# DLRM tower on one core: layer two of a tile issued among the next tile's products, feature transposes three tables later, nine tables picked and seventeen gathered

## The chip, the cores and the metric

The kernel runs on one core of a Trainium2 chip. The metric is the device time of one execution in microseconds (us). A profile is one execution; its span runs from the first to the last recorded instruction, and the execution's own time is a little longer than its span. Engines: PE is TensorE (PEld its weight loads), DVE is VectorE, ACT is ScalarE, POOL is GpSimd, SP issues DMAs.

## The reference

For a batch of 512, one row is looked up in each of 26 tables (six of 1000 rows, eleven of 1250, eight of 12500, one of 125000; all 128 wide, fp32). With the dense row that makes 27 features. All 351 pairwise dot products, followed by the dense row, go through three layers:

```
e = jnp.stack([tbl_0[ids[:, 0]], ..., tbl_25[ids[:, 25]]], axis=1)
T = jnp.concatenate([dense[:, None, :], embs], axis=1)
Z = jnp.einsum('bnd,bmd->bnm', T, T);  z = Z[:, iu0, iu1]
h = jnp.concatenate([z, r_dense], axis=1)
h = jnp.maximum(h @ W_top1 + b_top1, 0.0)      # 479 -> 512
h = jnp.maximum(h @ W_top2 + b_top2, 0.0)      # 512 -> 256
y = h @ W_top3                                 # 256 -> 1
```

## The kernel before, in words

The batch is cut into T = 4 tiles of 128. The smallest tables are "picked": the whole table is loaded, split into a high and a low fp32r part (`table_hi` by ACT, `table_lo` by DVE), and multiplied by one-hot matrices made from the ids, for all four tiles at once. A table of 1000 rows is 8 chunks of 125 rows, one of 1250 rows is 10 chunks; each chunk takes two matmuls on PE (high and low). DVE makes all one-hots of a table but the last (L541), ACT makes the last (L665, L668) and copies the picked feature out of PSUM into `feat` (L643). Seven tables are picked before the change: one of 1250 rows and six of 1000.

The other tables are "gathered": POOL issues one indirect DMA per table and tile (L363), which brings 128 rows of 512 bytes into `rows`, a double buffer by tile. Nothing but POOL's own pace and the release of that buffer (a tile's rows may be overwritten once the tile two earlier is transposed) holds the gathers back. Dense rows are loaded by SP.

A gathered feature stands batch-by-depth and has to be turned: PE transposes groups of four features into one half of `ps_t` (`turn`, L429), then ACT or DVE copies the group into `feat` (L372); `turner` says which of the two engines. `ps_t` is a ring of two; the transposes of the pair matrix (`turn_z`, L457) and of the first layer's output (`turn_h1`, L497) go through the same ring, in the order in which `steps` calls them. A use of the ring waits until the use two before it was copied out.

Per tile, `product` makes the dot products in four jobs (L446), which DVE and ACT copy into `gram` (L388); `blocks` transposes 32x32 blocks on DVE (`zb`, L590) and packs them (`zc`, L595); `turn_z` turns the pairs on PE; ACT and DVE split them into `z_hi` and `z_lo`; `l1` is layer one (dense part L472, pair part L481, relu on ACT L721); `turn_h1` and `l2` are layer two (L497, L510, then bias, relu and the product with the third layer's weights on DVE, L627 and L629). The dense part's operands `dense_hi` and `dense_lo` are made after a tile's second product job.

The order of all this on every engine is one function, `steps`, which each engine's program calls with its own version of each step; an engine works strictly in that order and waits on semaphores. The product jobs of a tile start when all its features stand in `feat`. In the last tile the last group of features is split in two, and layers one and two run in two halves.

Of the kernel before, what the change touches and what calls it, by code (L numbers as in the profile page):

```python
# [13 lines left out]
QUAD = 4  # L14
GROUP = 4
WARMING = 10
RAW = 3
TABLES = 3
RING = 12
# [11 lines left out]
def dlrm_tower(nc, dense, ids, ids_by_table, gathered_tables, picked_tables, table_of_slot,  # L31
               w1z, w1d, w2, b2, w3, out):
    B, D = dense.shape
    NG, NK = len(gathered_tables), len(picked_tables)
    NF = 1 + NG + NK
    NM = NF - 1
    T = B // P
# [4 lines left out]
    JOBS = TQ // JOB_QUADS  # L42
# [4 lines left out]
    TG = len(slots)  # L47
    W = 32

    def slots_of(t):  # L50
        return slots if t < T - 1 else slots[:-1] + [slots[-1][:-1], slots[-1][-1:]]

    def chunk_rows(j):
        first_m, end_m, fs = PAIR_CHUNKS[j]
        return (end_m - first_m) * fs
# [4 lines left out]
    with ExitStack() as ctx:  # L60
        def sb(name, shape, dt=F32):
            return ctx.enter_context(nc.sbuf_tensor(name, shape, dt))
# [4 lines left out]
        def sem(name):  # L67
            return ctx.enter_context(nc.semaphore(name))
# [23 lines left out]
        with ExitStack() as of_picks:  # L92
            def pick_sb(name, shape, dt=F32):
                return of_picks.enter_context(nc.sbuf_tensor(name, shape, dt))

            ids_bc = pick_sb("ids_bc", [P, RAW, B], I32)
            distance = pick_sb("distance", [P, B])
            table = pick_sb("table", [P, RAW, CMAX * D])
            table_hi = pick_sb("table_hi", [P, TABLES, CMAX * D], F32R)
# [5 lines left out]
        w1d_hi = sb("w1d_hi", [P, H1], F32R)  # L105
        w1d_lo = sb("w1d_lo", [P, H1], F32R)
        dense_hi = sb("dense_hi", [P, P], F32R)
        dense_lo = sb("dense_lo", [P, P], F32R)
# [10 lines left out]
        ids_in = [sem(f"ids_in_{n}") for n in range(2)]  # L119
        ids_bc_in = [sem(f"ids_bc_in_{n}") for n in range(RAW)]  # L120
        dense_in = [sem(f"dense_in_{n}") for n in range(2)]
        table_in = [sem(f"table_in_{n}") for n in range(RAW)]
        w1z_in = [sem(f"w1z_in_{n}") for n in range(2)]
# [25 lines left out]
        products_taken = [sem(f"products_taken_{n}") for n in range(2)]  # L149
# [6 lines left out]
        dense_lo_ready = sem("dense_lo_ready")  # L156
        l1_done = sem("l1_done")
        h1_ready = sem("h1_ready")
        h1_transposed = sem("h1_transposed")
        w1d_hi_ready = sem("w1d_hi_ready")  # L160
        w1d_lo_ready = sem("w1d_lo_ready")
# [34 lines left out]
        def table_loads(k):  # L196

            return sum(32 if splits[j][0] % 16 else 16 for j in range(k % RAW, k + 1, RAW))


        def z_parts(t):
            return [slice(0, CH)] if t < T - 1 else [slice(0, 2), slice(2, CH)]

        def h1_parts(t):
            return [slice(0, C1)] if t < T - 1 else [slice(0, C1 // 2), slice(C1 // 2, C1)]

        def h1_cols(part):
            return slice(part.start * P, part.stop * P)

        def ps_h1_of(t, n):  # L210
            cols = h1_cols(h1_parts(t)[n])
            return ps_h1[:, cols] if n == 0 else ps_g[:, 0, 0:cols.stop - cols.start]
# [4 lines left out]
        def chunk_of(j):  # L217
            if j == 0:
                return zb[:, PAIR_CHUNKS[0][0] - 1:PAIR_CHUNKS[0][1] - 1, :].rearrange("p m f -> p (m f)")
            return zc[:, j - 1, 0:chunk_rows(j)]  # L220
# [7 lines left out]

        def steps(pick, turn, product, blocks, turn_z, l1, turn_h1, l2):

            for k in range(NK):
                pick(k)
                if 0 < k <= TG:
                    turn(0, k - 1)
            for g in range(NK - 1, TG):
                turn(0, g)
            for t in range(T):
                more = t + 1 < T
                for n in range(JOBS):
                    product(t, n)  # L240
                    if n == JOBS - 2 and more:
                        turn(t + 1, 0)
                blocks(t)
                if more:
                    turn(t + 1, 1)
                turn_z(t)
                l1(t)
                if more:
                    turn(t + 1, 2)
                turn_h1(t)  # L250
                l2(t)
                if more:
                    for g in range(3, len(slots_of(t + 1))):
                        turn(t + 1, g)


        ring_uses = []
        steps(lambda k: None, lambda t, g: ring_uses.append(("features", t, g)), lambda t, n: None, lambda t: None,
              lambda t: ring_uses.extend(("z", t, n) for n in range(len(z_parts(t)))), lambda t: None,
              lambda t: ring_uses.extend(("h1", t, n) for n in range(len(h1_parts(t)))), lambda t: None)  # L260

        def ring(kind, t, n):
            return ring_uses.index((kind, t, n)) % 2

        def turner(t, g):

            return 1 if t == 0 else (1, 1, 0, 1, 0, 1)[g]

        def groups_turned(t, g, who):

            return len([u for u in ring_uses[:ring_uses.index(("features", t, g)) + 1]
                        if u[0] == "features" and turner(u[1], u[2]) == who])
# [5 lines left out]
        def wait_ring(eng, kind, t, n):  # L278

            at = ring_uses.index((kind, t, n))  # L280
            if at < 2:
                return
            before, bt, bn = ring_uses[at - 2]
            if before == "features":
                wait_turned(eng, bt, bn)
            elif before == "z":
                eng.wait_ge(z_lo_ready, bt + bn + 1)
            else:
                eng.wait_ge(h1t_lo_ready, bt + bn + 1)
# [5 lines left out]
        def _(sp):  # L295
            def load_ids(k):
                sp.dma_start(ids_bc[:, k % RAW, :], ids_by_table[k:k + 1, :].to_broadcast([P, B])).then_inc(ids_bc_in[k % RAW], 16)

# [93 lines left out]
        def _(pe):  # L392

            pe.wait_ge(ones_ready, 1)
            for _ in range(WARMING):
                pe.matmul(ps_h1[:, 0:P], ones[:], ones[:], start=True, stop=True)
# [52 lines left out]
                last.then_inc(products, 1)  # L449

            def turn_z(t):
                for n, part in enumerate(z_parts(t)):
                    pe.wait_ge(pairs_ready, t + n + 1)
                    wait_ring(pe, "z", t, n)
                    for j in range(part.start, part.stop):
                        at = (j - part.start) * P
                        last = pe.transpose(ps_t[0:chunk_rows(j), ring("z", t, n), at:at + P], chunk_of(j), ident[:])  # L457
                    last.then_inc(z_transposed, 1)

            def l1(t):  # L460
                if t > 0:
                    pe.wait_ge(h1_ready, t)
                else:
                    pe.wait_ge(w1d_lo_ready, 1)
                pe.wait_ge(dense_lo_ready, t + 1)
                parts = [(ps_h1_of(t, n), h1_cols(part)) for n, part in enumerate(h1_parts(t))]
                if len(parts) > 1:
                    for who in range(2):
                        pe.wait_ge(products_taken[who], (t + 1) * JOBS)
                for into, cols in parts:  # L470
                    for x, w in ((dense_hi, w1d_hi), (dense_hi, w1d_lo), (dense_lo, w1d_hi)):
                        pe.matmul(into, x[:], w[:, cols], start=(x is dense_hi and w is w1d_hi), stop=False)  # L472
                if t == 0:
                    pe.wait_ge(w1_lo_ready, 2)
                for ready, z, weights in ((z_hi_ready, z_hi, (w1z_hi, w1z_lo)), (z_lo_ready, z_lo, (w1z_hi,))):
                    for into, cols in parts:
                        for n, part in enumerate(z_parts(t)):
                            pe.wait_ge(ready, t + n + 1)
                            for j in range(part.start, part.stop):
                                for w in weights:  # L480
                                    last = pe.matmul(into, z[0:chunk_rows(j), j, :], w[0:chunk_rows(j), j, cols],  # L481
                                                     start=False, stop=(z is z_lo and j == CH - 1))
                        if z is z_lo:
                            last.then_inc(l1_done, 1)
# [15 lines left out]
            def l2(t):  # L500
# [12 lines left out]
                last.then_inc(l2_done, 1)  # L513

            steps(pick, turn, product, nothing, turn_z, l1, turn_h1, l2)

            pe.wait_ge(y_ready, T)
# [13 lines left out]
        def _(dve):  # L531
# [88 lines left out]
            def l2(t):  # L620
# [5 lines left out]
                if t < T - 1:  # L626
# [4 lines left out]
                                         accum_out=y[:, t:t + 1]).then_inc(y_ready, 1)  # L631

            steps(pick, turn, product, blocks, turn_z, l1, turn_h1, l2)

        @block.scalar
# [97 lines left out]
            act.copy(y_row[:], ps_h1[0:1, 0:B]).then_inc(y_row_ready, 1)  # L733


PICKED = 7


# [46 lines left out]
```

## Time and profile before

| | us |
|---|---|
| median of 3 runs (range) | 139.57 (138.52 to 139.98) |
| profiled execution, its own time | 139.76 |
| its span | 138.0 |
| picking phase, to the first product | 45.91 |
| tiles 0, 1, 2 (product start to product start) | 23.00, 23.05, 22.07 |
| tile 3, to the end of the span | 23.97 |
| PE busy over the span | 107.5 (78%) |
| POOL busy over the span | 83.6 (61%) |

The tiles are bounded by the starts of their first product, read from the timeline of PE. The profiled execution is within the range of the timed runs and 0.19 us above their median. Busy shares are averages over two quite different stages, so each stage is read by itself.

### The profile page before, as it was taken

Reading aid. Unit: us, or ns where it says so; the run is one execution under the profiler, and the core shown is the slowest. Engines: PE = TensorE matmul, PEld = TensorE weight load, DVE = VectorE, ACT = ScalarE, POOL = GpSimd, SP = SyncE. Lnnn points to the kernel's source line nnn. Section 1 sums busy time; section 2 is a strip of 40 time slices with the busy share of each in tenths; the row PEclk is TensorE's granted clock in tenths of the full one; section 3 lists DMA queues with packets and bytes.
Section 4 is the critical chain, followed back from the end, with each engine's and each line's share of the span. In section 5 each row is a group of like instructions: output and inputs, shape, how many; then the busy total and the mean of one; then the engine's idle time right before and its main releaser. Section 6 shows DMA issues by size and latency. Waiting matters only on the chain.

```text
span 138.0 us, 1801 instructions
## 1 busy us (share of the span) xinstructions
PE 107.5 (78%) x633; PEld 92.1 (67%) x633; DVE 72.6 (53%) x145; ACT 62.2 (45%) x101; POOL 83.6 (61%) x88
## 2 busy tenths in 40 slices
PE   6689993499999697497599389659919659965991
PEld 6558882478686696375599257659917549965960
DVE  5499879065985457554525730554382541367021
ACT  3073895259999368133216510224641341332041
POOL 7388888777878877787778777877787600000000
PEclk9986999869999999779999977999999996896899
DMA  2999999998211222222122212221222100000000
GB/s 68 264 267 288 293 268 333 260 289 270 59 40 38 57 62 59 57 57 53 42 57 61 53 43 57 57 56 39 62 57 57 42 15 0 0 0 0 5 0 1
DMA packets 7050, 13.06 MB, mean 95 GB/s; under 512 B 2265, under 2 KB 3545, under 8 KB 7042
## 3 DMA queue, kind: packets, MB, share of 16 engines
q1 hardware_dynamic: 4066, 7.91, 20.6%
q0 software_dynamic: 2432, 4.99, 13.5%
q10 hardware_dynamic: 544, 0.05, 0.4%
q8 instruction: 5, 0.08, 0.3%
q14 instruction: 3, 0.02, 0.1%
HBM read 12.94 MB, written 0.00 MB: 94 GB/s over the span
## 4 chain that ended last, share of the span: by engine, by line
PE 49%; POOL 14%; ACT 11%; DVE 10%; DMA 8%; issue 6%; DVEq 0%; ACTq 0%
PE ps_g L446 23%; POOL rows L363 14%; PE ps_h L481 9%; DVE zb L590 5%; PE ps_h L510 5%; DMA rows<-tbl,ids_sb 5%; DMA ids_sb<-ids 4%; PE ps_t L457 3%; PE ps_h L472 2%; ACT feat L643 2%; PE ps_t L497 2%; PE ps_t L429 2%; ACT feat L372 2%; ACT h L721 2%; DVE zc L595 2%
## 5 line engine op out<-in xcount | busy, mean ns | idle before, releaser
L363 POOL DMA_INDIRECT rows<-tbl,ids_sb x76 | 80.9, 1064 | 25.1 <-issue 22.9
L446 PE MATMUL ps_g<-feat 128*128 128x104 f32 x256 | 31.5, 284 | 4.8 <-DVE feat L372 2.8
L446 PEld LDWEIGHTS ps_g<-feat 128*128 128x128 f32 x256 | 30.7, 201 | 5.8 <-ACT feat L372 4.2
L415 PE MATMUL ps_g<-onehot,table_hi 125*128 125x512 f32 x58 | 23.8, 435 | 1.8 <-ACT table_hi L653 1.8
L388 DVE COPY gram<-ps_g 27x208 f32<-27x208 f32 x32 | 12.0, 376 | 21.1 <-PE ps_g L446 20.9
L415 PE MATMUL ps_g<-onehot,table_lo 125*128 125x512 f32 x58 | 23.0, 424 | 0.0
L541 DVE TENSOR_SCALAR onehot<-ids_bc,row_ids 125x512 fp32r<-125x512 int32 x51 | 20.9, 480 | 2.5 <-DMA ids_bc<-ids_by_table 2.5
L372 ACT COPY feat<-ps_t 128x512 f32<-128x512 f32 (+1 forms) x15 | 15.3, 1023 | 11.9 <-PE ps_t L429 11.7
L388 ACT COPY gram<-ps_g 27x208 f32<-27x208 f32 x32 | 10.3, 322 | 21.4 <-PE ps_g L446 21.2
L429 PE MATMUL ps_t<-ident,rows 128*128 128x128 f32 x80 | 11.9, 275 | 5.1 <-DMA rows<-tbl,ids_sb 4.2
L415 PEld LDWEIGHTS ps_g<-onehot,table_hi 125*128 125x128 f32 x58 | 11.7, 205 | 5.1 <-ACT table_hi L653 2.5
L429 PEld LDWEIGHTS ps_t<-ident,rows 128*128 128x128 f32 x80 | 9.4, 143 | 6.9 <-DMA rows<-tbl,ids_sb 5.1
L415 PEld LDWEIGHTS ps_g<-onehot,table_lo 125*128 125x128 f32 x58 | 12.3, 211 | 2.6
L549 DVE TENSOR_TENSOR table_lo<-table,table_hi 125x1024 fp32r<-125x1024 f32 (+1 forms) x8 | 8.9, 1120 | 7.6 <-ACT table_hi L653 7.6
L372 DVE COPY feat<-ps_t 128x512 f32<-128x512 f32 (+1 forms) x6 | 5.9, 986 | 9.2 <-PE ps_t L429 9.2
L457 PE MATMUL ps_t<-ident,zb 128*128 128x128 f32 x4 | 1.6, 404 | 11.5 <-DVE zc L595 11.5
L653 ACT CAST table_hi<-table 125x1024 fp32r<-125x1024 f32 (+1 forms) x8 | 7.8, 979 | 4.5 <-DMA table<-tbl 4.5
L457 PEld LDWEIGHTS ps_t<-ident,zb 128*128 128x128 f32 x4 | 0.6, 162 | 12.3 <-DVE zc L595 12.3
L721 ACT ACTIVATE h<-ps_h 128x512 f32<-128x512 f32 (+1 forms) x4 | 2.2, 544 | 14.5 <-PE ps_h L481 14.5
L643 ACT COPY feat<-ps_g 128x512 f32<-128x512 f32 x7 | 7.7, 1101 | 0.0
L481 PE MATMUL ps_h<-w1z_hi,z_hi 128*128 128x512 f32 (+7 forms) x16 | 7.6, 480 | 0.0
L590 DVE STREAM_TRANSPOSE zb<-gram 128x832 f32<-128x832 f32 (+2 forms) x5 | 7.0, 1422 | 0.1
(74 smaller groups left out, 122.0 us busy)
## 6 DMA issues: line engine op xcount, KB each, us to landing
table<-tbl SPq DMA_DIRECT2D x6, 448.0 KB
ids_bc<-ids_by_table SPq DMA_DIRECT2D x7, 256.0 KB, 6.8
rows<-tbl,ids_sb POOLq DMA_INDIRECT x76, 2.6
w1z_sb<-w1z SPq DMA_DIRECT2D x2, 512.0 KB, 8.5
table<-tbl SPq DMA_DIRECT2D x2, 280.0 KB
w_sb<-w SPq DMA_DIRECT2D x1, 512.0 KB, 9.6
table<-tbl SPq DMA_DIRECT2D x6, 52.0 KB
rows<-dense SPq DMA_DIRECT2D x4, 64.0 KB, 6.5
```

What stands on the lines that cost most here:

```text
L363: pool.indirect_dma_start(out=rows[:, t % 2, s, :], out_offset=None, in_=gathered_tables[s - 1], in_offset=bass.IndirectOffsetOnAxis(ap=id ...
L372: copy(feat[:, t, :, ss[0]:ss[-1] + 1].rearrange("p b f -> p f b"), ps_t[:, ring("features", t, g), 0:len(ss) * P].rearrange("p (f b) -> p ...
L388: last = copy(dst, src)
L415: mm = pe.matmul(ps_g[:, k % 4, :], (table_hi, table_lo)[part][0:n, k % TABLES, i * D:(i + 1) * D], onehot[0:n, chunk(k, i) % RING, :], st ...
L429: last = pe.transpose(ps_t[:, ring("features", t, g), i * P:(i + 1) * P], rows[:, t % 2, s, :], ident[:])
L446: last = pe.matmul(ps_g[:, 2 * (n % 2) + q // BANK_QUADS, at:at + QROW], feat[:, t, b:b + QUAD, :].rearrange("p b f -> p (b f)"), feat[:, ...
L481: last = pe.matmul(into, z[0:chunk_rows(j), j, :], w[0:chunk_rows(j), j, cols], start=False, stop=(z is z_lo and j == CH - 1))
L541: dve.tensor_scalar(onehot[0:n, chunk(k, i) % RING, :], ids_bc[0:n, k % RAW, :], row_ids[c][0:n, i:i + 1], None, ALU.is_equal).then_inc(on ...
L549: dve.tensor_tensor(table_lo[0:n, k % TABLES, cols], table[0:n, k % RAW, cols], table_hi[0:n, k % TABLES, cols].bitcast(F32), ALU.subtract ...
L590: dve.transpose(zb[:, m0:m1, :], gram[:, :, m0:m1].rearrange("p q m -> p m q")).then_inc(zb_ready, 1)
L643: act.copy(feat[:, :, :, 1 + NG + k], ps_g[:, k % 4, :].rearrange("p (t b) -> p t b", t=T)).then_inc(picked_taken, 1)
L653: act.copy(table_hi[0:n, k % TABLES, cols], table[0:n, k % RAW, cols]).then_inc(first_hi_ready if first else hi_ready, 1)
```

## The change

Three things change. `PICKED` goes from 7 to 9: the picked tables are now three of 1250 rows and six of 1000, and 17 tables are gathered per tile, 68 in all where there were 76; a tile still has five groups to turn, the last of two features where it had four. In the picking phase a group of tile 0 is turned three tables after its old neighbour's place: after tables 3 to 7 (counted from 0) where it was after tables 1 to 5. And in the tiles, `turn_h1` of a tile now stands after the next tile's second product job and `l2` after that tile's last product job; the dense part of layer one moves ahead of the pair transposes; the next tile's groups are turned after product jobs 1 and 2, after `turn_z` and after `l1`, and the engines that copy them alternate in another order.

```diff
+TURN_AFTER = 3
@@ steps
             for k in range(NK):
                 pick(k)
-                if 0 < k <= TG:
-                    turn(0, k - 1)
-            for g in range(NK - 1, TG):
+                if 0 <= k - TURN_AFTER < TG:
+                    turn(0, k - TURN_AFTER)
+            for g in range(max(0, NK - TURN_AFTER), TG):
                 turn(0, g)
             for t in range(T):
                 more = t + 1 < T
-                for n in range(JOBS):
-                    product(t, n)
-                    if n == JOBS - 2 and more:
-                        turn(t + 1, 0)
-                blocks(t)
+                product(t, 0)
+                product(t, 1)
+                if t > 0:
+                    turn_h1(t - 1)
+                if more:
+                    turn(t + 1, 0)
+                product(t, 2)
                 if more:
                     turn(t + 1, 1)
+                product(t, 3)
+                blocks(t)
+                if t > 0:
+                    l2(t - 1)
                 turn_z(t)
-                l1(t)
                 if more:
                     turn(t + 1, 2)
-                turn_h1(t)
-                l2(t)
+                l1(t)
                 if more:
                     for g in range(3, len(slots_of(t + 1))):
                         turn(t + 1, g)
+            turn_h1(T - 1)
+            l2(T - 1)
@@ turner
-            return 1 if t == 0 else (1, 1, 0, 1, 0, 1)[g]
+            return 1 if t == 0 else (1, 0, 1, 0, 1, 0)[g]
@@ turn_z of PE: the dense part comes here from l1
+                pe.wait_ge(dense_lo_ready, t + 1)
+                if t == T - 1:
+                    for who in range(2):
+                        pe.wait_ge(products_taken[who], (t + 1) * JOBS - 1)
+                for n, part in enumerate(h1_parts(t)):
+                    for x, w in ((dense_hi, w1d_hi), (dense_hi, w1d_lo), (dense_lo, w1d_hi)):
+                        pe.matmul(ps_h1_of(t, n), x[:], w[:, h1_cols(part)], start=(x is dense_hi and w is w1d_hi), stop=False)
@@
-PICKED = 7
+PICKED = 9
```

On ACT, in the picking phase before, the copy of the first turned group (L372, from `ps_t`) stands between the copy of the first picked feature (L643, from `ps_g`) and the split of table 3 (L653):

```order
L653 CAST table_hi<-table 125x1024
L665 ACTIVATE distance<-ids_bc,row_ids 125x512
L668 ACTIVATE onehot<-distance 125x512
L643 COPY feat<-ps_g 128x512
L372 COPY feat<-ps_t 128x4x128
L653 CAST table_hi<-table 125x1024
```

In the changed kernel the same place on ACT (the lines moved by nine: L662 is the split, L652 the copy of a picked feature, L381 that of a turned group):

```order
L662 CAST table_hi<-table 125x1280
L674 ACTIVATE distance<-ids_bc,row_ids 125x512
L677 ACTIVATE onehot<-distance 125x512
L652 COPY feat<-ps_g 128x512
L662 CAST table_hi<-table 125x1024
L674 ACTIVATE distance<-ids_bc,row_ids 125x512
L677 ACTIVATE onehot<-distance 125x512
L652 COPY feat<-ps_g 128x512
L662 CAST table_hi<-table 125x1024
L674 ACTIVATE distance<-ids_bc,row_ids 125x512
L677 ACTIVATE onehot<-distance 125x512
L652 COPY feat<-ps_g 128x512
L381 COPY feat<-ps_t 128x4x128
```

Two more tables are split, and their features' predecessors copied, before ACT comes to the first group that PE has turned.

On PE, at the passage from tile 0 to tile 1 before, the end of layer two of tile 0 (L510) stands ahead of the last two groups of tile 1 and of its products (L446), and the pair transposes (L457) follow them directly:

```order
L510 MATMUL ps_h<-w_hi,h1t_lo 128x256 x4
L429 MATMUL ps_t<-ident,rows 128x128 x8
L446 MATMUL ps_g<-feat 128x104 x24
L429 MATMUL ps_t<-ident,rows 128x128 x4
L446 MATMUL ps_g<-feat 128x104 x8
L429 MATMUL ps_t<-ident,rows 128x128 x4
L457 MATMUL ps_t<-ident,zb 128x128
```

In the changed kernel the same passage on PE (L490 is the pair part of layer one, L455 the products, L506 the transposes of the first layer's output, L438 the turned groups, L519 layer two):

```order
L490 MATMUL ps_h<-w1z_hi,z_lo 128x512 x4
L438 MATMUL ps_t<-ident,rows 128x128 x6
L455 MATMUL ps_g<-feat 128x104 x16
L506 MATMUL ps_t<-ident,h 128x128 x4
L438 MATMUL ps_t<-ident,rows 128x128 x4
L455 MATMUL ps_g<-feat 128x104 x8
L438 MATMUL ps_t<-ident,rows 128x128 x4
L455 MATMUL ps_g<-feat 128x104 x8
L519 MATMUL ps_h<-w_hi,h1t_hi 128x256
```

Layer two of tile 0 now starts behind the last product of tile 1. What follows it on PE, down to the pair part of layer one of tile 1:

```order
L519 MATMUL ps_h<-w_hi,h1t_lo 128x256 x4
L471 MATMUL ps_h<-w1d_hi,dense_hi 128x512
L471 MATMUL ps_h<-w1d_lo,dense_hi 128x512
L471 MATMUL ps_h<-w1d_hi,dense_lo 128x512
L477 MATMUL ps_t<-ident,zb 128x128
L477 MATMUL ps_t<-ident,zc 110x128
L477 MATMUL ps_t<-ident,zc 119x128
L477 MATMUL ps_t<-ident,zc 100x128
L438 MATMUL ps_t<-ident,rows 128x128 x4
L490 MATMUL ps_h<-w1z_hi,z_hi 128x512
```

The dense part (L471) moved from behind the pair transposes (L477) to ahead of them, and a turned group stands where PE goes from the transposes to layer one.

## Rows read from the trace of the kernel before

**Rows 1.** Stretches by tile: busy time of PE, PEld, DVE, ACT, POOL, PEclk, DMA share, GB/s.

```profile
45.91:68.91 23.00, 17.57 (x120) 15.66 (x120) 12.35 (x23) 9.35 (x17) 17.52 (x19) 0.93 0.22 55
...
91.96:114.03 22.07, 16.45 (x119) 14.37 (x120) 9.69 (x20) 8.24 (x16) 13.41 (x15) 1.00 0.17 46
114.03:138.00 23.97, 18.25 (x120) 16.61 (x120) 7.66 (x20) 5.82 (x16) 0.00 (x0) 0.86 0.00 1
```

**Rows 2.** Timeline of PE, picking phase: start, length, line, operation, [idle before, releaser].

```profile
25.94 0.72 PE L429 MATMUL ps_t<-ident,rows 128*128 128x128 f32 x4 [3.95 <-DMA rows<-tbl,ids_sb]
26.35 0.74 PE L415 MATMUL ps_g<-onehot,table_hi 125*128 125x512 f32 x1
...
29.85 0.39 PE L415 MATMUL ps_g<-onehot,table_hi 125*128 125x512 f32 x1
...
36.22 0.65 PE L429 MATMUL ps_t<-ident,rows 128*128 128x128 f32 x4 [0.26 <-DMA rows<-tbl,ids_sb]
...
40.38 0.60 PE L429 MATMUL ps_t<-ident,rows 128*128 128x128 f32 x4
40.73 0.48 PE L415 MATMUL ps_g<-onehot,table_hi 125*128 125x512 f32 x1
...
44.27 0.39 PE L415 MATMUL ps_g<-onehot,table_lo 125*128 125x512 f32 x1
```

**Rows 3.** Timeline of DVE, picking phase, with the same columns.

```profile
5.51 3.72 DVE L541 TENSOR_SCALAR onehot<-ids_bc,row_ids 125x512 fp32r<-125x512 int32 x9 [2.50 <-DMA ids_bc<-ids_by_table]
...
28.71 1.23 DVE L549 TENSOR_TENSOR table_lo<-table,table_hi 125x1024 fp32r<-125x1024 f32 x1 [4.23 <-ACT table_hi L653]
...
34.41 1.23 DVE L549 TENSOR_TENSOR table_lo<-table,table_hi 125x1024 fp32r<-125x1024 f32 x1 [1.71 <-ACT table_hi L653]
```

**Rows 4.** Timeline of ACT, picking phase: two successive copies of turned groups.

```profile
32.34 1.11 ACT L372 COPY feat<-ps_t 128x512 f32<-128x512 f32 x1
...
36.91 1.15 ACT L372 COPY feat<-ps_t 128x512 f32<-128x512 f32 x1 [0.30 <-PE ps_t L429]
```

**Rows 5.** Timeline of POOL: the 3rd, 35th and 68th of 76 gathers.

```profile
8.87 2.75 POOL L363 DMA_INDIRECT rows<-tbl,ids_sb  x1 [0.30 <-issue]
...
57.38 0.94 POOL L363 DMA_INDIRECT rows<-tbl,ids_sb  x1 [0.30 <-issue]
...
98.71 0.94 POOL L363 DMA_INDIRECT rows<-tbl,ids_sb  x1 [0.30 <-issue]
```

**Rows 6.** View of the gathers' line: issue to landing of 76 gathers, us.

```profile
DMA to landing us min/median/max: 2.4/2.6/8.4
```

**Rows 7.** Groups by line on the page: all of DVE's one-hots; busy, mean ns.

```profile
L541 DVE TENSOR_SCALAR onehot<-ids_bc,row_ids 125x512 fp32r<-125x512 int32 x51 | 20.9, 480 | 2.5 <-DMA ids_bc<-ids_by_table 2.5
```

**Rows 8.** Chain that ended last, tiles 2 and 3: start, us, engine, tile, line.

```profile
90.68 0.94 DVE feat L372
...
91.96 5.58 PE ps_g L446 x48
...
97.97 1.78 PE ps_g L446 x16
...
102.99 0.66 PE ps_t L457 x4
...
104.37 3.07 PE ps_h L481 x12
...
111.80 1.04 ACT feat L372
...
114.03 9.01 PE ps_g L446 x64
...
125.86 1.12 PE ps_t L457 x4
...
128.26 1.25 PE ps_h L481 x8
```

**Rows 9.** A stretch of the picking phase, with the columns of rows 1.

```profile
30.00:33.00 3.00, 3.00 (x17) 2.47 (x16) 2.71 (x7) 2.87 (x4) 2.39 (x3) 1.00 1.09 346
```

More of the change, by code:

```diff
@@ L451, in turn_z @@
             def turn_z(t):
+                if t > 0:
+                    pe.wait_ge(h1_ready, t)
+                else:
+                    pe.wait_ge(w1d_lo_ready, 1)
+                pe.wait_ge(dense_lo_ready, t + 1)
[5 more added lines that the diff above has]
+                        pe.matmul(ps_h1_of(t, n), x[:], w[:, h1_cols(part)], start=(x is dense_hi and w is w1d_hi), stop=False)
                 for n, part in enumerate(z_parts(t)):
@@ L460, in l1 @@
             def l1(t):
[L461 to L465, printed above, removed]
-                parts = [(ps_h1_of(t, n), h1_cols(part)) for n, part in enumerate(h1_parts(t))]
[L467 to L472, printed above, removed]
+                parts = [(ps_h1_of(t, n), h1_cols(part)) for n, part in enumerate(h1_parts(t))]
                 if t == 0:
```

## The prediction, made before the changed kernel ran

> **What bounds the kernel now.** I read the stretches first, cut at the first product of each tile: the picking phase takes 45.91 us, tiles 0 and 2 take 23.00 and 22.07, and from tile 3's first product to the end it is 23.97 [rows 1]. PE is busy some 16.5 to 18 us of each tile, so a tile holds five to six us in which PE waits, and the clock granted differs (0.93, 1.00, 0.86). Then the chain of waits shows where PE waits. In tile 2 the last product ends at 97.97 + 1.78 = 99.75, and the pair transposes start at 102.99: 3.24 us for copying and transposing on DVE and ACT, with nothing to do on PE after one turned group [rows 8]. Layers one and two follow in series, then the last group's copy (90.68, 0.94) and 0.34 until the product at 91.96.
>
> In the picking phase the timeline of PE shows something else: PE stood for 3.95 us until 25.94, behind transposes whose gathered rows had not landed; picks that were ready stood behind them in PE's order. After it the matmuls ran at the lower of the two clock levels: eight starts from 26.35 to 29.85, 0.438 us each, against (44.27 - 40.73) / 15 = 0.236 at the higher one [rows 2].
>
> Last, POOL. From its 35th gather to the 68th it issues one each 41.33 / 33 = 1.25 us, whatever the others do; from the 3rd to the 35th, under the picks, 48.51 / 32 = 1.52 [rows 5]. So the picks cost POOL 32 x 1.25 = 40.1 against 48.5: 8.4 us. A tile's 17 gathers will take 21.3 us, more than the tiles I work out below. POOL is thus a second lane, and the later of the two lanes sets tile 3.
>
> **The change, part by part.** *Picks.* Two tables of 1250 rows are added, 20 matmuls each: 2 x 20 x 0.236 = +9.4 on PE. The later turning takes out the 3.95 wait, the half-clock stretch behind it (3.50 - 8 x 0.236 = 1.6), the other gather wait of 0.26, and half of the last group (a group costs 40.73 - 40.38 = 0.35, so 0.18) [rows 2]: -6.0. First product at 45.91 + 3.4 = 49.3, I take 49.4. What must hide: ACT needs 36.91 - 0.30 - 32.34 = 4.27 us for a table with a turned copy [rows 4], PE 16 x 0.236 + 0.35 = 4.13; five such tables could cost 0.7. DVE needs 34.41 - 1.71 - 28.71 = 3.99 for a table of 1000 rows, but for one of 1250 nine one-hots of 3.72 and a split of about 1.25 x 1.23 = 1.5, 5.2 against PE's 4.7; the ring of twelve one-hots lets it run ahead, so I take nothing and keep 1 us for the range [rows 3]. The added loads are 2 x (0.64 + 0.26) = 1.8 MB; the DMA engines are full (share 1.09) at 346 GB/s between 30 and 33 us [rows 9], so that is 5.2 us more of full queues. The last picked table comes ahead of the later weights in SP's order, so it lands near 35, and its picks start after 43: hidden. On SP each load waits for the one-hots of three tables earlier; those behind it are other loads with the same slack.
>
> *Tiles.* I sum the new chain from one first product to the next. 64 product matmuls: 64/48 x 5.58 = 7.44. Three groups of transposes between them (layer two's and two turned groups), 97.97 - 97.54 = 0.43 each: 1.3. The gap to the pair transposes: 3.24. These: 0.66. Splitting `z_hi`: 104.37 - 103.65 = 0.72. Twelve matmuls of 512 columns at the picks' pitch: 2.83 (the chain has 3.07 with the drain, for which the next group does not wait). One group 0.43, its copy on DVE 0.94, the start 0.34 [rows 2, 8]. Sum 17.9, against 22.07 to 23.05. Layer two costs nothing here as long as it fits the 3.24 gap: 12 matmuls of 256 columns at 1.25/8 = 0.156 are 1.9, the dense part 3 x 0.236 = 0.7, together 2.6. If that cover were gone, up to 2.6 would come back per tile. The turned group after the pair transposes lies in the 0.72 of `z_hi`. Queued behind layer two's new places: DVE adds the bias before `z_lo`, about 1 us, but `z_lo` waits for the transposes and `z_hi` anyway (0.66 + 0.72); ACT's `h1t_hi` stands ahead of one turned copy, which has a product job of 1.9 to finish in. The relu on ACT is ahead of the last, half-sized group; that group ends about with DVE's.
>
> Tile 0 has no layer two before it (-0.43) but a gap of 3.24 filled by 0.7 only; before, its clock was 0.93 and it took 0.93 longer than tile 2, which I keep: 18.4. At the end of tile 2 the last group of tile 3 is split in two and the ring makes it wait for the copy before: 114.03 - 111.80 = 2.23 against 91.96 - 90.68 = 1.28, so +0.95 [rows 8]. Compute lane for tile 3's first product: 49.4 + 18.4 + 17.9 + 17.9 + 0.95 = 104.5.
>
> *Gathers.* Eight fewer: the last is the 68th, which started at 98.71 before [rows 5]. The median landing is 2.6 after the issue [rows 6], and from the previous copy's end to the product the last single feature took 2.23 - 1.04 = 1.19 [rows 8]: 98.71 + 2.6 + 1.2 = 102.5, if POOL loses under the picks no more than before. It should lose more, since they last longer and DVE no longer idles 4.23 and 1.71 us in them [rows 3]. From below: nothing. From above: the loss in proportion to the one-hots, 51 before [rows 7] and 69 now, 8.4 x 18/51 = 3.0. The time rates (3.4 + 5.9 us more of busy DVE at 8.4 / 37) give 2.1, so I take 2: 104.5. Both lanes meet there; that the next tile's buffers come free does not matter, as transposes of tile 1 are done long before POOL's 52nd gather.
>
> What slows POOL is told by the rows only as a coincidence with the picks. The Trainium skill, page "SBUF — State Buffer", section "SBUF: two separate sides", says that GpSimd cannot write the descriptors of its own DMAs while DVE runs an operation in a two-port mode, fully, not by sharing. By that rule each of the 69 one-hots would stop POOL for its whole length. The trace agrees in part only: 51 one-hots are 20.9 us busy on DVE [rows 7], and POOL lost 8.4.
>
> *Tail.* From tile 3's first product it took 23.97 [rows 1]. Added: one group of transposes, 0.43. Moved into the gap: the dense part, 128.26 - (125.86 + 1.12) = 1.28. The pair transposes at the higher clock, 0.66 for 1.12, because PE is busy in the gap now: -0.46 [rows 8]. Layer two of tile 2 fits the gap, as above. I keep the slow products (9.01 for 7.44), since PE idles before them as before. Tail 22.7.
>
> Sum against the profiled execution: 104.5 + 22.7 = 127.2 of span for 138.0, and 1.76 around it: 128.9 for 139.76. The median lies 0.19 lower, so the forecast is **128.7 us**.
>
> **The rivals.** *The wait for gathers comes back in the picks* (0.15). With DVE and DMA busier, rows land later (the longest landing is 8.4 us [rows 6]) and a turned group blocks PE once more for about 3.95. For: the queues are full for 5 us longer. Against: the group that waited until 25.94 is now asked for near 31. Then 49.4 + 3.5, tile 3 at 108.0: 132.2.
>
> *Everything at the better bound* (0.17): the higher clock holds because gaps are short, POOL loses nothing more; tile 3 at 102.5, tail 22.7 - 1.57 = 21.1: 125.2.
>
> *The overlap does not do what it says* (0.05): layer two's matmuls or DVE's part of it stand in the way of the next tile's chain, and of the 4.2 saved per tile only half comes: three tiles x 2.1 = +6.3: 135.0. The waits in the new order speak against it.
>
> *POOL is stopped for the whole of each one-hot* (0.03), the way to a kernel slower than before. It happens under the picks on POOL; price 69 x 0.41 = 28.3 us lost instead of 8.4 (0.41 is 3.72/9 [rows 3]), so the last gather starts at 98.7 + 19.9 = 118.6, tile 3 at 122.4, end at 146.6. It decides from a loss of some 21.5 us on, where tile 3 starts at 115.6. Against it stands that POOL lost less than half of the one-hots' time before. This is the skill's rule above taken at its word.
>
> **How the numbers follow.** The forecast has 0.56, its own range is 127 to 130.5. The remaining 0.04 is for what I do not see. The range over cases runs from the better bound, 125.2, to the returned gather wait, 132.4; it leaves out the half overlap, the stopped POOL and half of the unseen. About 1% is what a measurement of this kernel can tell from no change; only the stopped POOL and part of the unseen reach that far: faster 0.93, same 0.03, slower 0.04.
>
> **What would show it.** The first product near 49.4 and no gather wait on PE above 0.5 us before it; tile starts 18 apart; layer two between the last product and the pair transposes, with PE idle there 1 us or less; 68 gathers with the last issued near 100.7; tile 3's first product near 104.5, released by the copy of a late group. A last gather after 103 or a first product after 52 would make the prediction wrong on the slow side; tile 3 before 102 on the other.

## The result and the profile after

The changed kernel takes 132.89 us (median of 4 runs, 132.29 to 134.25) against 139.35 of the kernel before in the same comparison: ratio 0.955, interval 0.946 to 0.965. Forecast was 128.7 with a range up to 132.4; the gain is real, but about six tenths of the 10.7 that were forecast. The profiled execution took 132.36 with a span of 130.6, so the same 1.76 lie around the span. Executions of one kernel differ by some per cent even on one chip (the changed kernel took 129.58 to 136.26 on the third chip of the experiments), and a start or a loss read from a profile belongs to that one execution.

The stretches by tile answer to [rows 1] (columns: busy time of PE, PEld, DVE, ACT, POOL, granted clock, DMA share, GB/s):

```profile
51.99:70.87 18.88, 15.21 (x102) 13.43 (x102) 10.59 (x19) 8.15 (x16) 14.34 (x15) 0.91 0.19 53
70.87:89.25 18.38, 15.76 (x118) 14.15 (x118) 10.08 (x20) 7.28 (x15) 13.84 (x15) 1.00 0.21 54
89.25:109.23 19.98, 16.26 (x117) 14.20 (x118) 10.57 (x21) 7.07 (x15) 13.35 (x14) 1.00 0.19 50
109.23:130.60 21.37, 17.57 (x136) 15.56 (x136) 9.21 (x24) 6.33 (x17) 0.00 (x0) 1.00 0.01 1
```

The first product of tile 0 comes at 51.99, 6.1 later than before; the three tiles are shorter by 4.1, 4.7 and 2.1, the tail by 2.6. Against the forecast the first product is 2.6 late, the tiles 0.5, 0.5 and 1.1 long, and the tail 1.3 short: 3.4 together, the whole difference of 132.36 from 128.9.

The timeline of PE, in the picks and at the end of tile 2, shows which waits these are (start, length, line, operation, [idle before, releaser]); the first two rows answer to the waits of [rows 2]:

```profile
36.78 0.66 PE L438 MATMUL ps_t<-ident,rows 128*128 128x128 f32 x4 [1.42 <-DMA rows<-tbl,ids_sb]
...
42.65 0.66 PE L438 MATMUL ps_t<-ident,rows 128*128 128x128 f32 x4 [1.57 <-DMA rows<-tbl,ids_sb]
...
82.99 0.33 PE L477 MATMUL ps_t<-ident,zb 128*128 128x128 f32 x1 [1.18 <-DVE zc L604]
...
106.98 0.33 PE L438 MATMUL ps_t<-ident,rows 128*128 128x128 f32 x1 [0.39 <-DMA rows<-tbl,ids_sb]
108.14 0.33 PE L438 MATMUL ps_t<-ident,rows 128*128 128x128 f32 x1 [0.82 <-DMA rows<-tbl,ids_sb]
```

Gathered rows are late three times: twice in the picks (3.0 us, now at the higher clock), and again at the very end of the gathers, 1.2 us before tile 3. Between tiles the new order does its work: PE waits 1.18 for the pairs where it waited 2.81 before.

One reason why they are late shows on POOL, beside what DVE does there (the 3rd, 6th, 7th, 11th, 12th, 35th and 68th gather, which answer to [rows 5], then DVE's runs of one-hots):

```profile
8.86 2.65 POOL L372 DMA_INDIRECT rows<-tbl,ids_sb  x1 [0.30 <-issue]
...
14.91 2.46 POOL L372 DMA_INDIRECT rows<-tbl,ids_sb  x1 [0.30 <-issue]
17.68 4.66 POOL L372 DMA_INDIRECT rows<-tbl,ids_sb  x1 [0.30 <-issue]
...
28.48 1.68 POOL L372 DMA_INDIRECT rows<-tbl,ids_sb  x1 [0.30 <-issue]
30.47 2.81 POOL L372 DMA_INDIRECT rows<-tbl,ids_sb  x1 [0.30 <-issue]
...
63.98 0.94 POOL L372 DMA_INDIRECT rows<-tbl,ids_sb  x1 [0.30 <-issue]
...
105.65 0.94 POOL L372 DMA_INDIRECT rows<-tbl,ids_sb  x1 [0.30 <-issue]
```

```profile
13.61 3.65 DVE L550 TENSOR_SCALAR onehot<-ids_bc,row_ids 125x512 fp32r<-125x512 int32 x9
...
18.58 3.65 DVE L550 TENSOR_SCALAR onehot<-ids_bc,row_ids 125x512 fp32r<-125x512 int32 x9
...
27.19 2.85 DVE L550 TENSOR_SCALAR onehot<-ids_bc,row_ids 125x512 fp32r<-125x512 int32 x7
...
31.10 2.06 DVE L550 TENSOR_SCALAR onehot<-ids_bc,row_ids 125x512 fp32r<-125x512 int32 x5
```

One gather lasts 4.66 us and ends at 22.34, 0.11 after nine one-hots in a row end at 22.23. Three more end 0.11 or 0.12 after a run of one-hots (17.37, 30.16 and 33.28, after 17.26, 30.04 and 33.16). Beyond the 0.94 of an undisturbed gather these four take 7.9 us; other gathers beside one-hots are held up for less (1.53 us for the one from 13.07). From the 3rd to the 35th gather POOL takes 55.12 where its free pace would take 32 x 1.252 = 40.1: it loses 15.1 us, not 8.4 as before and not the 10.4 of the forecast, whose upper bound was 11.4. From the 35th on almost nothing is lost (41.67 for 33 x 1.252 = 41.3). So the last gather starts at 105.65, not at 100.7. The other reason is the way from issue to landing: the longest takes 10.5 us, where it was 8.4 before [rows 6].

### The profile page after: what moved, and what is told of

It reads as the page before. It is cut to its first block, busy times and chain, and to the rows that moved or that the text cites. A ratio compares the mean times of both kernels' runs of the same rounds, so it can differ in the third digit from the quotient of the medians.

```text
span 130.6 us, 1905 instructions
## 1 busy us (share of the span) xinstructions
PE 109.6 (84%) x665; PEld 93.5 (72%) x665; DVE 83.6 (64%) x166; ACT 66.7 (51%) x108; POOL 83.0 (64%) x80
## 3 DMA queue, kind: packets, MB, share of 16 engines
q0 software_dynamic: 2176, 4.46, 12.8%
## 4 chain that ended last, share of the span: by engine, by line
POOL 35%; PE 30%; DMA 10%; issue 10%; ACT 7%; DVE 5%; POOLq 1%; DVEq 0%; ACTq 0%
POOL rows L372 35%; PE ps_g L455 16%; DMA rows<-tbl,ids_sb 7%; PE ps_h L490 4%; DMA ids_sb<-ids 4%; PE ps_t L438 3%; DVE zb L599 3%; ACT feat L652 2%; PE ps_g L424 1%; ACT w1z_hi L682 1%; PE ps_h L519 1%; PE ps_t L506 1%; DVE feat L381 1%; POOLq L61 1%; PE ps_t L477 1%
## 5 line engine op out<-in xcount | busy, mean ns | idle before, releaser
L372 POOL DMA_INDIRECT rows<-tbl,ids_sb x68 | 80.3, 1180 | 22.6 <-issue 19.8
L455 PE MATMUL ps_g<-feat 128*128 128x104 f32 x256 | 30.5, 274 | 4.2 <-DVE feat L381 3.1
L455 PEld LDWEIGHTS ps_g<-feat 128*128 128x128 f32 x256 | 29.4, 192 | 5.2 <-ACT feat L381 2.7
L424 PE MATMUL ps_g<-onehot,table_hi 125*128 125x512 f32 x78 | 30.7, 413 | 2.0 <-DVE onehot L550 1.9
L550 DVE TENSOR_SCALAR onehot<-ids_bc,row_ids 125x512 fp32r<-125x512 int32 x69 | 28.4, 480 | 4.3 <-DMA ids_bc<-ids_by_table 4.3
L424 PE MATMUL ps_g<-onehot,table_lo 125*128 125x512 f32 x78 | 29.7, 400 | 0.0
L397 DVE COPY gram<-ps_g 27x208 f32<-27x208 f32 x32 | 12.0, 376 | 15.7 <-PE ps_g L455 15.3
L397 ACT COPY gram<-ps_g 27x208 f32<-27x208 f32 x32 | 10.4, 324 | 21.9 <-PE ps_g L455 21.7
L424 PEld LDWEIGHTS ps_g<-onehot,table_hi 125*128 125x128 f32 x78 | 15.0, 194 | 5.7 <-ACT table_hi L662 2.8
L424 PEld LDWEIGHTS ps_g<-onehot,table_lo 125*128 125x128 f32 x78 | 15.3, 197 | 3.3
L438 PE MATMUL ps_t<-ident,rows 128*128 128x128 f32 x72 | 11.7, 284 | 4.4 <-DMA rows<-tbl,ids_sb 4.4
L381 ACT COPY feat<-ps_t 128x512 f32<-128x512 f32 (+2 forms) x14 | 13.4, 955 | 3.4 <-PE ps_t L438 3.3
L438 PEld LDWEIGHTS ps_t<-ident,rows 128*128 128x128 f32 x72 | 8.7, 144 | 6.7 <-DMA rows<-tbl,ids_sb 5.8
L558 DVE TENSOR_TENSOR table_lo<-table,table_hi 125x1024 fp32r<-125x1024 f32 (+2 forms) x10 | 11.8, 1189 | 2.3 <-ACT table_hi L662 2.3
L662 ACT CAST table_hi<-table 125x1024 fp32r<-125x1024 f32 (+2 forms) x10 | 10.4, 1045 | 4.9 <-DMA table<-tbl 4.9
L381 DVE COPY feat<-ps_t 128x512 f32<-128x512 f32 (+1 forms) x7 | 6.5, 935 | 7.9 <-PE ps_t L438 7.8
L652 ACT COPY feat<-ps_g 128x512 f32<-128x512 f32 x9 | 9.9, 1103 | 0.0
L720 ACT CAST z_hi<-ps_t 128x512 fp32r<-128x512 f32 (+1 forms) x5 | 2.4, 500 | 12.8 <-PE ps_t L477 12.8
L674 ACT ACTIVATE distance<-ids_bc,row_ids 125x512 f32<-125x512 int32 x9 | 6.5, 726 | 4.7 <-PE ps_g L424 3.8
L490 PE MATMUL ps_h<-w1z_hi,z_hi 128*128 128x512 f32 (+7 forms) x16 | 6.9, 440 | 0.8 <-ACT z_hi L720 0.8
(74 smaller groups left out, 111.2 us busy)
```

The source lines that it names most:

```text
L372: pool.indirect_dma_start(out=rows[:, t % 2, s, :], out_offset=None, in_=gathered_tables[s - 1], in_offset=bass.IndirectOffsetOnAxis(ap=id ...
L381: copy(feat[:, t, :, ss[0]:ss[-1] + 1].rearrange("p b f -> p f b"), ps_t[:, ring("features", t, g), 0:len(ss) * P].rearrange("p (f b) -> p ...
L397: last = copy(dst, src)
L424: mm = pe.matmul(ps_g[:, k % 4, :], (table_hi, table_lo)[part][0:n, k % TABLES, i * D:(i + 1) * D], onehot[0:n, chunk(k, i) % RING, :], st ...
L438: last = pe.transpose(ps_t[:, ring("features", t, g), i * P:(i + 1) * P], rows[:, t % 2, s, :], ident[:])
L455: last = pe.matmul(ps_g[:, 2 * (n % 2) + q // BANK_QUADS, at:at + QROW], feat[:, t, b:b + QUAD, :].rearrange("p b f -> p (b f)"), feat[:, ...
```

## The experiments

Twelve runs were made, four on each of three chips: tiles only to small one-hots on the first, two-input one-hots to eight picked on the second, both small and the last three rows on the third; "before" and "changed" are the comparison above. The kernel before had a median of 138.73, 139.17 and 140.36 on the three chips. Times are medians of four or six executions, or a single one; the other columns come from one profiled execution. "Loss" is what POOL takes from the 3rd to the 35th gather beyond 40.1 us. All edits are to the changed kernel unless said otherwise. "First" is the first product of the tile. The profile of "weights behind" and that of "changed, third chip" show the slowest of their executions.

| kernel | time, us | loss | last gather | first, tile 0 | first, tile 3 |
|---|---|---|---|---|---|
| before | 139.35 | 8.4 | 108.7 | 45.9 | 114.0 |
| changed | 132.89 | 15.1 | 105.7 | 52.0 | 109.2 |
| tiles only | 138.12 | 9.4 | 110.4 | 47.1 | 114.0 |
| picks only | 145.70 | 15.3 | 105.6 | 50.5 | 120.1 |
| small loads | 129.75 (one) | 12.5 | 103.0 | 49.2 | 106.6 |
| small one-hots | 133.37 (one) | 6.6 | 97.4 | 51.6 | 108.6 |
| both small | 128.60 (one) | 5.8 | 96.8 | 48.8 | 105.5 |
| two-input one-hots | 146.63 (one) | 8.3 | 100.8 | 64.9 | 121.9 |
| turn after 4 | 131.59 | 13.1 | 104.5 | 50.0 | 108.1 |
| weights behind | 134.78 | 12.8 | 103.6 | 54.0 | 111.0 |
| eight picked | 135.11 | 11.9 | 107.3 | 47.4 | 111.2 |
| changed, third chip | 133.80 | 16.6 | 107.8 | 50.9 | 111.5 |
| turn after 4, third chip | 135.75 | 12.0 | 102.9 | 55.0 | 111.6 |
| both edits, third chip | 136.88 | 18.3 | 108.3 | 53.9 | 112.0 |

**The parts apart.** The changed tiles with the old picks:

```diff
-TURN_AFTER = 3
+TURN_AFTER = 1
-PICKED = 9
+PICKED = 7
```

> The changed order of the tiles alone: seven tables picked, turning in the picks as before. If POOL is a second lane that sets tile 3 (the theory since the result), 76 gathers issue as before, the last at 108.7, land 2.6 later and tile 3's first product follows 1.2 behind, at 112.5; with a tail of 21.4 to 22.7 the span is 134 to 135, the time 136 to 137 (2 to 2.5% less than before). If only the order on PE counts, 45.9 + 18.9 + 18.4 + 18.9 = 102.1 for tile 3's first product and 125.5 to 126.5 for the time.

138.12 beside 138.73 for the kernel before on that chip (range 135.63 to 140.12): no gain that can be told from the scatter, where 136 to 137 was expected. The last gather came at 110.4, not at 108.7. PE's timeline shows where the gain of the tiles went:

```profile
89.20 1.11 PE L438 MATMUL ps_t<-ident,rows 128*128 128x128 f32 x4 [4.35 <-DMA rows<-tbl,ids_sb]
91.73 6.26 PE L455 MATMUL ps_g<-feat 128*128 128x104 f32 x32 [1.41 <-ACT feat L381]
```

A single wait of 4.35 for gathered rows, then products at the lower clock (6.26 for 32, where the changed kernel takes 3.79). Tile 3 starts at 114.0 as before, 3.6 behind the last gather, and PE waits 0.33 and 0.66 for gathered rows just ahead of it: POOL's lane holds it. And the picks with the old tiles (in the kernel before):

```diff
-                if 0 < k <= TG:
-                    turn(0, k - 1)
-            for g in range(NK - 1, TG):
+                if 0 <= k - 3 < TG:
+                    turn(0, k - 3)
+            for g in range(max(0, NK - 3), TG):
-PICKED = 7
+PICKED = 9
```

> Nine tables picked and turned three tables later, the tiles in the old order. If the parts add up as the traces show them: first product near 52 as in the changed kernel (6 later than before), tiles of 22 to 23 us, and the old tail: 52 + 3 x 22.5 + 23.5 = 143 of span, 144 to 145 of time, 3 to 4% slower than before. A rival: the eight gathers less release the tiles and it is no slower than before, 139.

145.70, about 7.0 more than before and a little over the 144 to 145 expected. So the parts alone give about -0.6 and +7.0, together -6.5: each lane has to be shortened for the other to pay. The gathers' loss is 15.3 here too, so it belongs to the picks, not to the tiles' order.

**One-hots or queues.** Two theories for POOL's loss: DVE's one-hots stop it, or the full DMA queues do. First empty queues:

```diff
+                    if k >= RAW:
+                        cols = slice(0, D)
                     sp.dma_start(table[0:cut, k % RAW, cols], src[0:cut, cols]).then_inc(loaded, 16)
...
+                b = B if k < RAW else 64
```

> The changed kernel, with the loads of picked tables 3 to 8 cut to 128 of their columns and of their ids to 64: it leaves most of these tables out, while DVE, ACT and PE do all their work. From about 16 us on the DMA queues are nearly empty. If full DMA queues slow POOL's gathers: POOL's loss from the 3rd to the 35th gather falls from 15 to 7 us or less, the long gathers after 16 us (4.7, 2.8, 2.0) vanish. If DVE's one-hots do: the loss stays at 12 to 16 us. With both theories the landing falls to 2.6 us, so PE's gather waits (1.4 and 1.6) vanish or shrink; time 128 to 129 with the first, 130 to 132 with the second.

Then small one-hots:

```diff
+                    b = B if k < 2 else 32
-                    dve.tensor_scalar(onehot[0:n, chunk(k, i) % RING, :], ids_bc[0:n, k % RAW, :],
+                    dve.tensor_scalar(onehot[0:n, chunk(k, i) % RING, 0:b], ids_bc[0:n, k % RAW, 0:b],
```

> The changed kernel, with DVE's one-hots of tables 2 to 8 written for 32 of the 512 batch rows: it leaves these features wrong for the rest, the loads and the matmuls stay whole. If DVE's one-hots slow POOL: the loss from the 3rd to the 35th gather falls from 15 to 6 us or less, the last gather starts near 97, no gather wait on PE in the picks above 0.5 us, time 127.5 to 129. If full DMA queues do: the loss stays at 12 to 16, the waits of 1.4 and 1.6 stay, time 131 to 133.

Small loads leave most of six tables and of their ids out; small one-hots leave most of seven features wrong. The stretch from 24 to 30 us with small loads, then in the changed kernel, then with small one-hots (columns as above):

```profile
24.00:30.00 6.00, 6.00 (x29) 4.94 (x29) 6.00 (x14) 5.51 (x7) 5.09 (x4) 1.00 0.21 58
```

```profile
24.00:30.00 6.00, 6.00 (x30) 4.94 (x29) 6.00 (x15) 5.59 (x8) 5.09 (x4) 1.00 1.05 260
```

```profile
24.00:30.00 6.00, 6.00 (x31) 4.95 (x30) 2.68 (x9) 4.78 (x6) 4.78 (x5) 1.00 1.05 272
```

With the DMA engines at a share of 0.21 instead of 1.05 POOL still starts four gathers; with DVE at 2.68 us instead of 6.00, and the DMA engines still at 1.05, it starts five. The loss is 12.5 with nearly empty queues and 6.6 with small one-hots. In the seven other profiles with nine tables and whole one-hots of one input it lies between 12.0 and 18.3, so 12.5 shows no effect of the queues on POOL, while 6.6 lies far outside: the one-hots make the larger part of it. The 5.8 that both edits leave have no cause shown; tables 0 and 1 keep their whole one-hots there. Yet the time with small one-hots missed what was expected of it (133.37, not 127.5 to 129); small loads came at 129.75, close to the 130 to 132 of the theory of the one-hots. The reason is again on PE, with small one-hots:

```profile
33.19 0.47 PE L424 MATMUL ps_g<-onehot,table_hi 125*128 125x512 f32 x1 [1.25 <-DVE onehot L551]
34.38 0.50 PE L424 MATMUL ps_g<-onehot,table_lo 125*128 125x512 f32 x1 [0.71 <-DVE table_lo L559]
```

and on DVE ahead of it:

```profile
32.81 0.39 DVE L551 TENSOR_SCALAR onehot<-ids_bc,row_ids 125x32 fp32r<-125x32 int32 x2 [5.15 <-DMA ids_bc<-ids_by_table]
```

The ids of table 5 (counted from 0) are late. The queues are full until 45 us (share 1.01 from 42 to 45); now the loads come late, and the first product is at 51.6 without any gather wait. With small loads it is at 49.24, the forecast's own 49.4. Both edits together:

> The changed kernel with both taken away: loads of tables 3 to 8 cut (128 columns, 64 ids) and DVE's one-hots of tables 2 to 8 written for 32 of 512 batch rows; it leaves those features wrong and those tables partly out. If the two together made the difference from the forecast: first product 48.3 to 49.4, POOL's loss 6 or less, last gather before 97, tile 3's first product 104 to 105.5 with no wait for a gather, span 126 to 128. If something else lengthened the tiles: first product as said, tile 3's first product still 107 or later.

```profile
48.84 3.82 PE L458 MATMUL ps_g<-feat 128*128 128x104 f32 x32 [1.14 <-ACT feat L656]
...
104.39 0.30 PE L441 MATMUL ps_t<-ident,rows 128*128 128x128 f32 x1 [1.09 <-DVE feat L384]
105.46 3.79 PE L458 MATMUL ps_g<-feat 128*128 128x104 f32 x32 [0.77 <-DVE feat L384]
```

No wait for a gather is left at tile 3 (the last group waits for a copy, as the ring makes it), and the time is 128.60: close to the forecast's 128.9 for a profiled execution, once neither one-hots nor loads are in the way. In part that is luck: the three tiles are still 1.5 longer than forecast, and a tail of 21.3 for 22.7 hides it.

**The kind of the instruction.** The same one-hots with a second tensor from SBUF:

```diff
-                    dve.tensor_scalar(onehot[0:n, chunk(k, i) % RING, :], ids_bc[0:n, k % RAW, :],
-                                      row_ids[c][0:n, i:i + 1], None, ALU.is_equal).then_inc(onehot_ready[0], 1)
+                    dve.scalar_tensor_tensor(out=onehot[0:n, chunk(k, i) % RING, :], in0=ids_bc[0:n, k % RAW, :],
+                                             scalar=row_ids[c][0:n, i:i + 1], in1=ones_b[0:n, :],
+                                             op0=ALU.is_equal, op1=ALU.mult).then_inc(onehot_ready[0], 1)
```

> The changed kernel with DVE's one-hots made by an operation that has a second tensor from SBUF (times ones): the same results, 0.55 to 0.65 us for each where it was 0.41, so DVE is busier than before under the picks and becomes their bound (first product 57 to 60, time 137 to 140). If it is the kind of the one-hot instruction that stops POOL: POOL's loss from the 3rd to the 35th gather falls from 15 to 8 or less. If it is any work of DVE beside the gathers, or their number: 15 or more.

```profile
L554 DVE SCALAR_TENSOR_TENSOR onehot<-ids_bc,row_ids,ones_b 125x512 fp32r<-125x512 int32 x69 | 46.6, 744 | 1.8 <-DMA ids_bc<-ids_by_table 1.8
```

DVE is busy 46.6 us with them where it was 28.4, and the loss falls from 15.1 to 8.3. So it is the kind of the one-hot, not DVE's work as such. The time was underrated (146.63, not 137 to 140), since each keeps DVE busy for 46.6 / 69 = 0.68 us, not 0.55 to 0.65.

**Ways to a better kernel.** Turning one table later still (`TURN_AFTER = 4`):

> The changed kernel with each group of tile 0 turned one table later still (after tables 4 to 8). It takes the gather waits of 1.4 and 1.6 off PE: first product 49.5 to 50.5 for 52.0. If the last gather sets tile 3 (POOL loses 15 as before, last issue near 105.6, tile 3's first product near 109.2), the time stays within 0.7 of the changed kernel's 132.9. If the late first product sets it, the whole 2 us come through: 130 to 131.

The first product came to 50.03, 2.0 earlier, tile 3 to 108.13, 1.1 earlier, as the last gather is 1.2 earlier (PE waits 0.40 and 0.92 for rows there); 131.59, ratio 0.947 (0.939 to 0.955) to the kernel before. That lies between the two cases expected, and the interval overlaps that of the changed kernel. The weights' loads behind the tables:

```diff
-                if k in W1_BEFORE:
-                    n = W1_BEFORE.index(k)
-                    sp.dma_start(w1z_sb[:, halves[n], :], w1z[:, halves[n], :]).then_inc(w1z_in[n], 16)
                 load_table(k)
+            for n in range(2):
+                sp.dma_start(w1z_sb[:, halves[n], :], w1z[:, halves[n], :]).then_inc(w1z_in[n], 16)
```

> The changed kernel with the two loads of layer one's pair weights (1 MB) behind the last picked table in SP's order. If full queues delay the picked tables and the gathers' landing: the picks lose the waits on loads and most of the gather waits, first product 49.5 to 50.5; POOL's loss 12.5 to 15 as where the loads were small, tile 3's first product 107 to 109; time 130.5 to 132.5. If the queues do not matter: first product 52, time 132.9 as before.

Its four executions took 130.61, 133.78, 135.77 and 135.81. In the profile, which is that of 135.81, two gathers of 4.0 and 3.6 us around 30 made PE wait 3.38 at 43, and the first product came at 54: that execution missed what was expected. The one of 130.61 did not, so what this order of loads is worth stays open. Eight tables (`PICKED = 8`):

> The changed kernel with eight tables picked and eighteen gathered (72 gathers). Between the two kernels: POOL's loss 11 to 12, first product near 48.5, last gather near 107.3 (four more at 1.25, 3.3 less lost), tile 3's first product near 111, time 133.5 to 135. If the picks set the time, it is faster than the changed kernel by 2 or more: 130.

135.11 at a ratio of 0.966 (0.955 to 0.976), with the last gather at 107.3 and tile 3 at 111.2, as the second lane says. That it is worse than nine tables (0.946 to 0.965, and not on this chip) is likely but not shown. The last three ran beside each other on a third chip:

> Turning one table later still and the 1 MB of weights behind the picked tables, together. The turning keeps late gathers off PE, the order of loads keeps late tables off it: first product 49.3 to 50, POOL's loss 13 as in both single edits, last gather 103.5 to 104.5, tile 3's first product 107 to 108, time 129.8 to 131.5, 1 to 2% under the changed kernel. If the last gather is all that counts: 131.5 as with the later turning alone.

> The changed kernel again, on the chip of the two beside it: 132 to 133.5. If the length of the gather waits in the picks changes from execution to execution, its first product lies anywhere between 50.5 and 53.5 and its time follows by half or less.

> Turning after tables 4 to 8 again, beside the changed kernel on one chip: 131.0 to 132, 0.5 to 1.5% under it; first product 49.8 to 50.3 since no gather is waited for in the picks.

Here turning after 4 was not better than the changed kernel: 135.75 (134.8 to 136.7, and one far outlier of 186) beside 133.80 (129.58 to 136.26); 131 to 132 was expected. Both edits together took 136.88, not 129.8 to 131.5, with a loss of 18.3 in the profile, not 13. The first product of turning after 4 is at 54.98, with no wait for gathers; PE waits 0.96, 0.60 and 1.07 for DVE's one-hots and splits, and ACT's waits name the loads, in this kernel on the third chip and then on the second:

```profile
ACT table_hi L662 <- DMA table<-tbl: 10.2, 7, 3.9
```

```profile
ACT table_hi L662 <- DMA table<-tbl: 6.3, 4, 4.1
```

(total us, times, longest). Which of the two versions is faster stays open; no version that surely beats the changed kernel was found.

## Why the prediction was wrong, step by step

*Two lanes, the later sets tile 3*: right. The changed tiles alone gained nothing to speak of, the picks alone cost about 7.0, and both lanes ended within 1.2 us of each other: tile 3 started at 109.2, and without PE's wait for gathers it would have been about 108.0. Both were put at 104.5.

*Tiles*: nearly right. 18.9, 18.4 and 20.0 for 18.4, 17.9 and 18.9; layer two lies in the gap, and PE still waits 1.2 there for "1 us or less". With both suspects small the tiles are 18.9, 18.4 and 19.3, so about 0.5 per tile was undercounted and 0.6 of tile 2 is the late gather. In tile 1 half of the 0.5 lies at its end: from the start of the last transposes to the next product it is 89.25 - 87.28 = 1.97, where the sum has 0.43 + 0.94 + 0.34 = 1.71. It counts one turned group there, but PE turns two, of four features and of two.

*Tail*: 22.7 forecast, 21.4 measured. The products ran at the higher clock (3.79 and 3.72 for 32), which the forecast kept for its better bound. Why is not shown: PE idled 0.39, 0.82 and 0.77 ahead of them, and in another execution of the same kernel (third chip) the first 32 took 5.42 after 1.06 and 0.77. This step came out better by luck.

*POOL's extra loss under the picks*: wrong, and the first failed step. "I take 2", from above 3.0, in proportion to the one-hots; it was 6.7. Here 18 one-hots more than 51 raised the loss by 80%. The trace before held one thing against a proportion: in DVE's pause of 4.23 [rows 3] POOL ran at its free pace, four gathers of 0.94 each:

```profile
24.51 0.94 POOL L363 DMA_INDIRECT rows<-tbl,ids_sb  x1 [0.30 <-issue]
...
28.25 0.94 POOL L363 DMA_INDIRECT rows<-tbl,ids_sb  x1 [0.30 <-issue]
```

DVE's waits for `table_hi` fell from 7.6 us in all to 2.3 with the change. That the lost pauses made the difference is argued, not shown: with the same one-hots the changed kernel lost 15.1 while DVE paused for 4.1 us in all between 8 us and its last one-hot, and turning after 4 lost 13.1 with pauses of 1.2. Most of the longest gathers end with a run of one-hots, and others pass in its middle, so the loss of one execution may hang on how the two fall together. For 69 one-hots it was 12.0 to 18.3 us; the forecast's 10.4 and its upper bound of 11.4 lie below all of them.

The Trainium skill's rule (page "SBUF — State Buffer", section "SBUF: two separate sides"), that DVE in a two-port mode keeps GpSimd from writing its descriptors, was held at 0.03, because POOL had lost less than half of the one-hots' time before. The runs agree with its direction: small one-hots and another kind of instruction each take away 6.8 to 8.5 us of loss. They differ in size: the 69 one-hots are 28.4 us of DVE and POOL lost 15.1, so it is not stopped for the whole of each. That the one-hots run in such a mode is assumed; no run shows it.

*No gather wait in the picks, first product at 49.4*: wrong, by 2.6. This is the first rival, put at 0.15, with 3.0 us in two waits instead of 3.5 in one. Its cause is the step above, with the landing beside it: the 11th gather starts at 28.48 (24.51 before) and its group reaches PE at 36.78. The sum put this wait at nothing, because the group that had waited was asked for near 31. That group did pass without a wait, at 31.09; the two after it waited. Taking away the loads alone or the one-hots alone removed these waits.

*Loads hidden*: right in the profile of the changed kernel, where PE waits for no load once the picks have started, though DVE waited 1.06 us for ids at 34. With small one-hots, and with turning after 4 on the third chip, the first product came at 51.6 and 55.0 with no gather wait at all, behind late loads and ids. I set the last table's landing (near 35) against its picks; with small one-hots it was the ids of table 5 that came late, which the sum does not look at.

## What to carry to other kernels

A loss that one engine causes another is no rate per instruction: with the same 69 one-hots it was 12.0 to 18.3 us, so give it a wide range, and ask what may have held it down before scaling it. Where two lanes end together, price both and test each edit alone, since here the two halves of a change gave -0.6 and +7.0 alone and -6.5 together. While the DMA queues are full, ask of every load and not only of the last whether it is hidden: here, with the late gathers gone, late ids cost 2.0 us in their place.

## What the runs showed of the hardware

A one-hot of 512 columns by one operation with one tensor input takes 0.41 us of DVE (28.4 / 69) and slows POOL's indirect DMAs beside it: the longest in the changed kernel lasts 4.66 us for 0.94 and ends 0.11 after the run of one-hots. The form with two tensor inputs takes 0.68 (46.6 / 69) and slows them less (a loss of 8.3 for 15.1). The first product's time of one and the same picking phase varied with chip and execution, from 50.5 to 52.0 for nine tables and `TURN_AFTER = 3`, and from 50.0 to 55.0 for 4.
